# A resampling and NAF block kernel: batches written out, products of the turn of the batch moved, the split spread, and the output bias folded into the last FIR eviction

**Profile.** The page is one execution under the profiler, slowest core; times in us unless marked ns, Lnnn a source line. Parts: engine busy times, 40 slices in busy tenths (PEclk is TensorE's granted clock), DMA queues, the critical chain, the costliest instruction groups (busy, mean ns, idle before and its releaser), DMA issues.

```text
span 4268.4 us, 129656 instructions
## 1 busy us (share of the span) xinstructions
PE 4089.7 (96%) x49344; PEld 3153.3 (74%) x49344; DVE 2998.0 (70%) x5336; ACT 2170.3 (51%) x3270; POOL 1407.0 (33%) x1125
## 2 busy tenths in 40 slices
PE   5999999999999997999999999999999999999995
PEld 4999999999999997766666666666666666666662
DVE  7778888888888887566666666666666666666666
ACT  2555555555555553344644644654654554564554
POOL 3111111111111111444443543444443443444441
PEclk7999999999999998999999999999999999999998
DMA  1344444444444443835435535534634534544632
GB/s 42 84 121 124 125 125 125 125 124 125 125 125 125 125 125 98 192 84 129 116 89 134 126 84 122 137 87 109 144 84 115 134 91 108 137 99 98 142 83 69
DMA packets 366300, 486.27 MB, mean 114 GB/s; under 512 B 30048, under 2 KB 292448, under 8 KB 341600
## 3 DMA queue, kind: packets, MB, share of 16 engines
q1 hardware_dynamic: 362928, 484.73, 45.9%
q10 hardware_dynamic: 3248, 0.24, 0.1%
HBM read 350.65 MB, written 134.22 MB: 114 GB/s over the span
## 4 chain that ended last, share of the span: by engine, by line
PE 87%; DVE 6%; ACT 3%; issue 3%; POOL 1%; ACTq 0%; DMA 0%; DVEq 0%; SPq 0%; POOLq 0%
PE bank L853 22%; PE bank L682 19%; PE bank L837 13%; PE bank L674 11%; PE bank L667 8%; PE bank L872 5%; PE bank L890 5%; PE bank L881 4%; DVE gate L1419 1%; PE bank L842 1%; ACT t_gate L1036 1%; DVE split L1379 1%; ACT t_out L1041 1%; DVE t_out L1131 1%; ACT t_gate L1013 1%
## 5 line engine op out<-in xcount | busy, mean ns | idle before, releaser
L853 PE MATMUL bank<-split,w_hi 128*128 128x512 f32 x4608 | 1209.1, 407 | 0.0
L628 POOL TENSOR_TENSOR split<-rawc,split 64x640 fp32r<-64x640 f32 (+1 forms) x512 | 785.4, 1534 | 819.6 <-DVE split L1379 781.1
L853 PEld LDWEIGHTS bank<-split,w_hi 128*128 128x128 f32 x4608 | 833.9, 190 | 189.5 <-issue 19.5
L968 ACT ACTIVATE res<-bank 128x512 f32<-128x512 f32 x1024 | 556.2, 595 | 802.5 <-PE bank L674 802.5
L1390 DVE SCALAR_TENSOR_TENSOR gate<-bank,col_o,t_gate 64x512 f32<-64x512 f32 x512 | 380.7, 744 | 823.7 <-ACT t_gate L1013 765.9
L682 PE MATMUL bank<-t_out,res 128*64 128x68 f32 x24576 | 844.1, 225 | 2.5 <-DVE res L1205 2.5
L674 PE MATMUL bank<-t_out,res 64*128 64x134 f32 x8192 | 835.4, 281 | 3.2 <-DVE res L1187 3.2
L1013 ACT ACTIVATE t_gate<-bank,col_o 64x512 f32<-64x512 f32 x512 | 350.2, 684 | 949.3 <-PE bank L853 944.6
L682 PEld LDWEIGHTS bank<-t_out,res 128*64 128x64 f32 x24576 | 771.3, 137 | 68.3 <-DVE res L1205 2.8
L1187 DVE TENSOR_TENSOR res<-res,bank 128x512 f32<-128x512 f32 x1024 | 658.2, 684 | 197.9 <-ACT res L968 184.1
L674 PEld LDWEIGHTS bank<-t_out,res 64*128 64x128 f32 x8192 | 734.0, 187 | 3.7 <-DVE res L1187 3.6
(11 more groups left out here) (140 smaller groups left out, 3233.9 us busy)
## 6 DMA issues: line engine op xcount, KB each, us to landing
rawc<-l_out SPq DMA_DIRECT2D x192, 576.0 KB, 7.5
res<-in_x SPq DMA_DIRECT2D x256, 256.0 KB, 3.0
l_out<-res SPq DMA_DIRECT2D x256, 256.0 KB, 2.3
stage<-l_out SPq DMA_DIRECT2D x512, 128.0 KB, 2.9
res<-l_out SPq DMA_DIRECT2D x128, 512.0 KB, 6.8
out_y<-t_out SPq DMA_DIRECT2D x256, 256.0 KB, 3.1
rawc<-l_out SPq DMA_DIRECT2D x64, 544.0 KB, 7.2
stage<-in_L_conv_pw_w ACTq DMA_DIRECT2D x4, 32.0 KB, 3.2
```

The source lines that it names most:

```text
L628: pool.tensor_tensor(low, rawc[lanes, slot, half * HALF_ROWS + lo:half * HALF_ROWS + hi, :], low, ALU.subtract).then_inc(split_done, 1)
L853: mm = nc.tensor.matmul(acc[:, :], w_hi[:, t, :], window(slice(0, P), i % 2, t), start=False, stop=(t == 8), skip_group_check=True)
L968: nc.scalar.activation(z[:, par, c, :, :].rearrange("p m u -> p (m u)"), bank[(1, 5)[par] + c][:, :], ACT.Copy, scale=SLOPE).then_inc(z_sc ...
```

**Old kernel.**

| what | value |
|---|---|
| median time of three runs | 4270.76 us |
| profiled execution: time, span | 4270.2 us, 4268.4 us |
| mean granted clock of TensorE, share of full speed | 0.988 |
| busy in the whole span: TensorE, VectorE, ScalarE, GpSimd | 96%, 70%, 51%, 33% |
| FIR stage, 150 to 1630 us: TensorE, VectorE busy | 1480.0 us, 1217.9 us |
| batches, 2100 to 4200 us: TensorE, VectorE, ScalarE, GpSimd busy | 2035.3, 1333.5, 1116.5, 913.0 us |
| start of sigmoid's table load in the turns of batches 1, 2 and 3 | 1820.57, 1978.06, 2135.09 us |
| so one batch written out (1) and the first of the loop (2) | 157.49 us, 157.03 us |
| table load of the sigmoid at the turn (L1064) | 1283 ns |
| copy of 128x512 out of PSUM by VectorE in the FIR stage (L1205) | 692 ns |
| waits of TensorE's feed-forward products for `gate_ffn`, 1900 to 4200 us | 8.4 us, 15 times |
| same waits, 1700 us to the end | 30.5 us, 30 times |

**Computes.**

```python
# layer 0
y = x + bias
y = repeat 2x in rows and columns; y = conv_same(y, up_filter)        # 12 x 12, an outer product
y = where(y >= 0, y, 0.2 * y) * sqrt(2)
y = conv_same(y, dn_filter); x = mean over 2 x 2
# layer 1
y = ln2d(x, ln1_w, ln1_b)                 # mean and variance over H and W of each channel
y = pw(y, pw1_w, pw1_b)                   # 64 -> 128
y = dwconv3(y, dw_w, dw_b)
y = simple_gate(y)                        # first half times second half, 64 channels
w = sigmoid(pw(y.mean(axis=(2, 3)), sca_w, sca_b))
y = pw(y * w, pw2_w, pw2_b)
x = x + beta1 * y
y2 = pw(ln2d(x, ln2_w, ln2_b), pw3_w, pw3_b)
y2 = pw(simple_gate(y2), pw4_w, pw4_b)
return x + beta2 * y2
```

**Change tried.** The loop over batches is replaced by 17 calls. The product of the channel sums (`sca_done`) moves from behind the convolution block of slot 0 into it, between the low and the high taps. The product `b3_done` moves behind the convolution block of its slot, and what uses it on VectorE one slot on. The two halves of the split and the pieces of its low part are spread over the slots of a chunk. `pw2_b * beta1 + pw4_b * beta2` is no longer added by a ScalarE pass over each output block, but by VectorE when it evicts the last FIR product, so that it is already in `l0_out`; both normalisations take the mean away again. The four vectors are loaded along the free dimension and spread for that. Loads and constants that fall away, and the path for filters of higher rank, are left out here.

```diff
@@ -331,15 +333,8 @@
 
 
 
-            batch(0, True, False, B > 1)
-            if B > 2:
-                batch(1, True, True, True)
-            if B > 3:
-                with eng.Fori(0, B - 3) as i:
-                    batch(i + 2, True, True, True)
-            if B > 1:
-                batch(B - 1, True, True, False)
-            batch(B, False, True, False)
+            for b in range(B + 1):
+                batch(b, b < B, b > 0, b + 1 < B)
 
 
 
...
@@ -350,7 +345,7 @@
         LN1_AT = FFN_AT + TAIL - 4
         SPLIT_AT = SLOTS - BLOCKS
         PIECES = ((0, 0, 5), (0, 5, PART_ROWS), (1, 0, 5), (1, 5, PART_ROWS))
-        PIECE_AT = ((0,), (1,), (2, 3), ())
+        PIECE_AT = ((0,), (1,), (2,), (3,))
         CONV_BANKS = (bank[0], bank[1], bank[2], bank[7])
         spare = bank[5]
 
...
@@ -896,6 +895,19 @@
                 for i in range(SLOTS):
                     if tail and i == LN2_AT + 2:
                         swap_stats(b - 1)
+                    def between():
+                        if tail and i == 0:
+
+                            pe.wait_ge(gtot_ready, b)
+                            if not (isinstance(b, int) and b == 1):
+                                pe.wait_ge(gate2_ready, (b - 1) * TAIL)
+                            nc.tensor.matmul(spare[:, 4:5], wsca[:, :], gtot[:, :], start=True,
+                                             stop=True).then_inc(sca_done, 1)
+
+                    if conv:
+                        conv_block(b, i, between)
+                    else:
+                        between()
                     if tail and i == LN2_AT + 3:
 
                         pe.wait_ge(ln2_ready, b)
...
@@ -903,15 +915,6 @@
                             mm = nc.tensor.matmul(spare[:, 8 + o:9 + o], wbd3[:, o, :], ln2ab[:, 1:2],
                                                   start=True, stop=True)
                         mm.then_inc(b3_done, 1)
-                    if conv:
-                        conv_block(b, i)
-                    if tail and i == 0:
-
-                        pe.wait_ge(gtot_ready, b)
-                        if not (isinstance(b, int) and b == 1):
-                            pe.wait_ge(gate2_ready, (b - 1) * TAIL)
-                        nc.tensor.matmul(spare[:, 4:5], wsca[:, :], gtot[:, :], start=True,
-                                         stop=True).then_inc(sca_done, 1)
                     if tail and PW2_AT <= i < LN2_AT:
                         if i == PW2_AT:
                             pe.wait_ge(w2_ready, b)
...
@@ -1027,19 +1028,13 @@
 
             def ffn_block(b, j):
                 n = b * TAIL + j
-                if j < TAIL:
-                    if not (isinstance(b, int) and b == 0 and j < 2):
-                        act.wait_ge(gate2_ready, n - 1)
-                    for half in range(2):
-                        act.wait_ge(u_done, n * 2 + 1 + half)
-                        to, of = slice(C * half, C * half + C), slice(C - C * half, P - C * half)
-                        nc.scalar.activation(t_gate2[to, j % 2, :], bank[5 + half][of, :], ACT.Identity,
-                                             bias=bias3[of, 1:2]).then_inc(tgate2_ready, 1)
-                if j >= 3:
-                    o = j - 3
-                    act.wait_ge(sum_ready, n - 2)
-                    nc.scalar.activation(t_out[:, o // 2 % 2, o % 2, :], t_out[:, o // 2 % 2, o % 2, :],
-                                         ACT.Identity, bias=col[:, OUTB:OUTB + 1]).then_inc(outb_ready, 1)
+                if not (isinstance(b, int) and b == 0 and j < 2):
+                    act.wait_ge(gate2_ready, n - 1)
+                for half in range(2):
+                    act.wait_ge(u_done, n * 2 + 1 + half)
+                    to, of = slice(C * half, C * half + C), slice(C - C * half, P - C * half)
+                    nc.scalar.activation(t_gate2[to, j % 2, :], bank[5 + half][of, :], ACT.Identity,
+                                         bias=bias3[of, 1:2]).then_inc(tgate2_ready, 1)
 
             def sqrt_first(n, lo, hi):
                 act.wait_ge(var1_ready, n + 1)
...
@@ -1065,7 +1060,7 @@
                                              bias=col[:, SCAB:SCAB + 1]).then_inc(attn_ready, 1)
                     if tail and i == LN2_AT + 1:
                         sqrt_var(b - 1)
-                    if tail and FFN_AT <= i < FFN_AT + TAIL + 3:
+                    if tail and FFN_AT <= i < FFN_AT + TAIL:
                         ffn_block(b - 1, i - FFN_AT)
 
                     c = i // BLOCKS + 2
...
@@ -1137,6 +1132,16 @@
             for s in range(2):
                 own = slice(64 * s, 64 * s + 64)
                 prep(nc.vector.tensor_scalar(wsca[:, own], bank[4][:, 0:C], 1.0 / HW, None, ALU.mult))
+            dve.wait_ge(rows_landed, 64)
+            prep(nc.vector.tensor_tensor(rows[:, 0, :], rows[:, 0, :], rows[:, 1, :], ALU.mult))
+            prep(nc.vector.tensor_tensor(rows[:, 2, :], rows[:, 2, :], rows[:, 3, :], ALU.mult))
+            prep(nc.vector.tensor_tensor(outb_bc[:, :, :], rows[:, 0, :].unsqueeze(1).to_broadcast([P, B, C]),
+                                         rows[:, 2, :].unsqueeze(1).to_broadcast([P, B, C]), ALU.add))
+            outb_flat = outb_bc[:, :, :].rearrange("p b c -> p (b c)")
+
+            def out_bias(at, n):
+                return outb_flat[:, bass.ds(at, n)].unsqueeze(2).to_broadcast([P, n, W])
+
             before_paths = made[0]
             OUT_PARTS = 6
 
...
@@ -1195,8 +1194,9 @@
                     if kk % 2 == 0 and not (isinstance(h, int) and h < 4):
 
                         dve.wait_ge(y_stored[slot], (h - kk) * 4)
-                    nc.vector.tensor_copy(y[:, slot, pos:pos + 2, :].rearrange("p m w -> p (m w)"),
-                                          bank[4][:, 0:2 * W]).then_inc(y_ready, 1)
+                    nc.vector.tensor_tensor(y[:, slot, pos:pos + 2, :],
+                                            bank[4][:, 0:2 * W].rearrange("p (m w) -> p m w", w=W),
+                                            out_bias(h * 2, 2), ALU.add).then_inc(y_ready, 1)
                 if live[3]:
                     h, par = g - 3, (k - 3) % 2
                     dve.wait_ge(s3_done, h + 1)
...
@@ -1362,23 +1363,22 @@
                 link(nc.vector.tensor_tensor(ab[:, 1:2], lnt[:, 6:7], col[:, b_:b_ + 1], ALU.add))
                 dve.sem_inc(ln2_ready, 1)
 
-            def split_chunk(b, c):
+            def split_half(b, c, half):
 
                 slot, q = c % 2, b * CHUNKS + c
                 if not (isinstance(b, int) and b == 0 and c < 2):
                     dve.wait_ge(conv_done, (q - 1) * BLOCKS)
-                if c == 0:
+                if c == 0 and half == 0:
 
                     nc.vector.memset(split[:, slot, 0, :].bitcast(F32), 0.0)
-                if c == CHUNKS - 1:
+                if c == CHUNKS - 1 and half == 1:
 
                     nc.vector.memset(split[:, slot, 2 * PART_ROWS - 1, :].bitcast(F32), 0.0)
                 dve.wait_ge(chunk_normed, q + 1)
-                for half in range(2):
-                    lo, hi = part_rows(c, half)
-                    nc.vector.tensor_copy(split[:, slot, half * PART_ROWS + lo:half * PART_ROWS + hi, 1:W + 1],
-                                          rawc[:, slot, half * HALF_ROWS + lo:half * HALF_ROWS + hi, :]
-                                          ).then_inc(split_hi, 1)
+                lo, hi = part_rows(c, half)
+                nc.vector.tensor_copy(split[:, slot, half * PART_ROWS + lo:half * PART_ROWS + hi, 1:W + 1],
+                                      rawc[:, slot, half * HALF_ROWS + lo:half * HALF_ROWS + hi, :]
+                                      ).then_inc(split_hi, 1)
 
             def gate_block(b, i, tail):
                 n = b * SLOTS + i
...
@@ -1444,8 +1445,8 @@
                         gate_ffn(b - 1, i - FFN_AT - 1)
                     following = (b, i // BLOCKS + 1) if i < SPLIT_AT else (b + 1, 0)
                     if conv and i < SPLIT_AT or nxt and i >= SPLIT_AT:
-                        if i % BLOCKS == 0:
-                            split_chunk(*following)
+                        if i % BLOCKS < 2:
+                            split_half(*following, i % BLOCKS)
                     if tail and i == 0:
                         dve.wait_ge(attn_ready, b)
                         nc.vector.tensor_scalar(wbd2_b[:, :], wbd2[:, :], attn[:, :], None,
...
@@ -1466,15 +1467,17 @@
                     if tail and i == LN2_AT + 1:
                         norm_coefs(b - 1)
                     if tail and i == LN2_AT + 2:
-                        nc.vector.tensor_scalar(w3_rows_b[:, :], w3_rows[:, :], ln2ab[:, 0:1], None, ALU.mult)
+                        nc.vector.tensor_scalar(w3_rows_b[:, :], w3_rows[:, :], ln2ab[:, 0:1], None,
+                                                ALU.mult).then_inc(w3_ready, 1)
+                        dve.wait_ge(w3_ready, 4 * b - 3)
```

(36 more changed lines are left out.)

**Outcome.** The kernel now needs 3.7% more time.

The changed kernel takes 4431.91 us (median of four runs, 4426.29 to 4434.91) beside 4272.77 us for the kernel before on the same chip: a ratio of 1.0369, 95% interval 1.0351 to 1.0387. It is 159 us slower, where 31 us less was forecast.

A forecast was written before the change was run, and what follows sets the result against it. The prediction took TensorE to bound both stages, its idle in the batches being almost all semaphore waits. It summed 4270.8 - 19 - 10 - 4 - 1 + 3 = 4240 us, between 4225 and 4261 us.

The forecast's parts named there:

- three of which are touched here: Batches: of TensorE's semaphore waits, almost all its idle, the change touches those for coefficients, low part of x2, scaled weights.
- The strongest way to the other side: FIR stage loop: broadcast-bias addition costs VectorE 0.1 us more in 512 steps, +51 us, ending at 4290 us; slower: chance 0.07.
- The forecast of an equal price there: FIR stage eviction on VectorE: the addition replacing a 128x256 copy of 418 ns costs the same, so no change.
- The wait for the second normalisation's coefficients: TensorE in the batches: 23.6 us in 16 visits goes, hidden by a convolution block except in the last batch; 19 us off.
- The wait for the low part of x2: TensorE in the batches: 14.4 us in 15 visits; without ScalarE's 0.73 us output bias ahead of the copy, 10 us off.
- that for the gate: TensorE's wait for the gate: about 4 us off the table's 8.4 us, without ScalarE's output bias.
- 1 us more at the very end: Kernel end: the last of 256 ScalarE output-bias passes gives 1 us; the others are otherwise off the path.
- The wait for the scaled attention weights: TensorE in the batches: 20.6 us stays, running over gate eviction, table load, sigmoid and 1.06 us multiply, not the moved product.
- Writing the batches out is worth nothing: Loop over batches: writing it out gains nothing, since written-out and first looped batch take nearly the same time.
- The two batches compared: Written-out batch and first looped one, 157.49 and 157.03 us from sigmoid to sigmoid, the ground for valuing writing out at nothing.
- The new costs, 3 us: About 2 us VectorE preparation ahead of the FIR stage, plus 1 to 2 us where TensorE asks sooner for the gate total.

**Why the prediction was wrong.**

The kernel became 159 us slower (ratio 1.0369), where 31 us less was forecast. The main cause is one small part of the change that the prediction did not price at all: the last piece of the low part of the split was moved from slot 2 to slot 3 on GpSimd. With this line put back alone the kernel took 4209.9 us instead of 4431.9 us; with this line alone changed, the kernel before took 4570.2 us instead of 4270.4 us. In slot 3 the piece stands behind the low part of x2, the input of the feed-forward products, which depends through ScalarE on the feed-forward products of the slot before. The chain of gates (1.39 us), normalisation pass (2.31 us), high part of x2 (0.61 us), low part (1.27 us) and piece (1.44 us) takes 7.3 us with its hand-overs, TensorE has 4.04 us of work for it, and at four chunks of each of 15 batches it waited: three times 3.1 to 3.2 us and, where ScalarE's pass is not in the chain, 0.8 us, 155.6 us in 60 waits. Two controls bear the chain out. With ScalarE's pass behind the copy of x2 the longest wait fell from 3.2 to 1.1 us and the time to 4288.4 us; with the piece ahead of the x2 part in the same slot 3, the wait was gone and the kernel took 4268.0 us.

The clock made it worse. After two such waits the granted clock was 0.73 and 0.75 over the next 6 us, and 18 low products took 3.1 and 3.8 us instead of the 2.4 us after a wait that left the clock at 1.00. Slower low products came after 34 of the 45 long waits. TensorE was busy for 4156.8 us against 4093.5 us with the line put back, 63 us more for the same products.

The steps one by one:

- The step that failed is the list of what acts on TensorE's waits: "three of which are touched here". It looked only at waits that the kernel before has, and took off their price; a wait that the move on GpSimd would bring has no term in the sum, and no reason is given for that. What it cost is 222 us. GpSimd was only 33% busy; what counts is where in its order the piece stands, and whom the instruction ahead of it waits for. The trace before has the instructions of this chain with their durations.
- "The strongest way to the other side", a dearer eviction in the FIR stage, was the wrong place too. The forecast of an equal price there held: the addition of 128x256 takes 418 ns, as the copy did.
- The wait for the second normalisation's coefficients was forecast to lose 19 us. It fell from 23.6 to 3.4 us, and what is left is the last batch, as forecast.
- The wait for the low part of x2, forecast to lose 10 us, lost all its 14.4 us; that for the gate, forecast to lose 4 us and 1 us more at the very end, fell from 30.5 to 19.2 us: all 8.4 us in the batches and 2.9 us in the last turn. The mechanism (ScalarE's pass of 0.73 us out of the way) fits, though no run takes it out alone; the sizes were too small.
- The wait for the scaled attention weights was to stay at 20.6 us. It fell to 7.2 us (6.9 us in the changed kernel). The path was read rightly, over gate, table load, sigmoid and multiply, and not over the product that moved. But the multiply was taken at its 1.06 us, which was not its own price: it takes 0.29 us in every batch of the kernel with the line put back, and had a median of 1.07 us and a least of 0.29 us before. At the turn read before the change, GpSimd's split pieces ran beside it; with the line put back they are done 1.7 us ahead of it.
- "Writing the batches out is worth nothing" was wrong by some 15 us: with the loop put back beside the good placement of the piece the kernel took 4225.5 us instead of 4209.9 us. The two batches compared, 157.49 and 157.03 us, were not the test they seemed. VectorE idles at each of the loop's 12 returns (3.0 us before the change, 5.7 us with the other parts in) and starts its split late. At the turns that end these two batches the multiply took 1.33 and 0.99 us and ended with a piece of the split on GpSimd, which is why the loop's cost did not show there, as far as can be argued.
- The new costs, 3 us, were of the right size or less: the wait for the gate total grew from 1.8 to 3.6 us, and the wait for the bands at the start stayed as it was (19.9 and 19.8 us).

Without the moved piece the change gains 60.5 us, twice the forecast. TensorE's waits account for it in the profiles: 23.6 to 3.4 (the coefficients), 45.9 to 20.2 (all waits of the feed-forward products) and 24.0 to 10.0 us (of the products with the attention weights) are 59.9 us less. How much of this each other part gives was measured for two of them only, the loop (15.6 us) and the spread of VectorE's split (13.7 us). They overlap with the rest and are not to be added up.

Why the multiply was slow stands in the traces. In the kernel before, at the turn that the prediction read, a piece of the split on GpSimd ran when the multiply started:

```profile
2449.16 1.92 POOL L628 TENSOR_TENSOR split<-rawc,split 64x640 fp32r<-64x640 f32 x1 [10.91 <-DVE split L1379]
```

It ended at 2451.08 us, and the multiply (2450.11 us, 1.06 us long) at 2451.17 us. The same holds at each of 45 turns at which a piece was running: 15 in the kernel before, 15 with the moved piece alone, 15 with both halves of VectorE's split in slot 0. The multiply took from 0.35 to 1.43 us and ended 0.08 to 0.09 us after the piece every time. At the 83 other turns of the eight profiles no piece was running, and it took 0.28 to 0.29 us. So what it takes beyond 0.29 us is set by how long GpSimd's running piece still lasts. The trace before had both cases: 1.06 us at the turn that was read, 0.29 us at the last turn.

The Trainium skill, on the page "SBUF — State Buffer", section "SBUF: two separate sides", has a GpSimd operation and a VectorE operation in a two-port mode (or with two SBUF inputs) exclude each other for a whole instruction. The 45 ends agree with it as to what is waited for; that this multiply runs in such a mode, no trace here shows, and 0.08 us behind the piece is less than the 0.29 us that it takes alone.

**What to carry to other kernels.**

An engine that is idle two thirds of the time can still set the pace: before work is moved a slot later on it, read what then stands ahead of it in that engine's order, and follow that instruction's own inputs back to TensorE. Add the chain up against the work that TensorE has between the two ends; if it does not fit, the rest is a wait at every pass, and waits of over 3 us here mostly brought a lower clock on top (34 of 45). And the length of an instruction in one row may hold a wait for another engine: compare its shortest and its median before it is taken as a price. Such a step can hide other costs behind it, so that comparing two stretches which both have it says little about them.

**What the hardware showed that was not expected.**

- The clock's loss grows faster than the waits. With waits of at most 1.1 us (58.6 us in all) TensorE was busy for 4104.2 us, with 3.2 us (155.6 us) for 4156.8 us, with 3.8 us (180.4 us) for 4237.7 us. These are the same products throughout. Waits of at most 1.4 us were never followed by slower low products (2.3 us, 90 times in these three kernels); waits of 3.1 to 3.2 us were in 34 of 45 cases, waits of 3.2 to 3.8 us in 44 of 45.
- VectorE idles at each return of a loop over batches, 3.0 us on average in one kernel and 5.7 us in another, while TensorE shows no idle of its own there.
- A multiply of 128x128 on VectorE takes 0.29 us. Started while GpSimd is in a piece of the split, it ended 0.08 to 0.09 us after that piece, 45 times of 45, and so took up to 1.43 us.
